# A list of its own for the last chunk's second attention pass, a transposed first expert product, and the attention bias on GpSimd

## What was changed

The second attention pass and mixture of chunk 7 get a stream of their own, `w`, so that the model may interleave them with chunk 6's. Chunks 6 and 7 take the base weights from a second place (the buffer `u`), and chunk 6's gated expert values lie in `hm` and not in `xw`. The experts' first product gives its output transposed (experts x rank on partitions, 512 tokens in the columns); the gates are spread over the ranks, turned, and multiplied in. The output projection's bias is no longer a matmul but is added to the residual on GpSimd. The values' loads are apart from the keys' and go to one buffer. The numbers of `PHASE` for `s` and `x` differ.

```diff
+    got = [("out", c, 0), ("ht", c, 0), ("ht", c, 1), ("ht", c, 2), ("ht", c, 3)] + ([("bo", c - 1)] if c else [])
...
-def x_plan():
+def x_plan(chunks):
     got = []
-    for c in range(CHUNKS):
+    for c in chunks:
...
-        got += [("hh", c), ("gh", c), ("lora", c), ("base", c, 0)]
+        early = 0 if c < CHUNKS - 2 else 4
+        got += [("hh", c)] + [("base", c, t) for t in range(early)] + [("lora", c), ("gh", c)]
         for t in range(TT):
-            got += [("fin", c, t), ("mixed", c, t)] + ([("base", c, t + 1)] if t + 1 < TT else [])
+            got += ([("base", c, t)] if t >= early else []) + [("fin", c, t), ("mixed", c, t)]
...
-WORK = {"x": 176.0, "s": 103.0, "y": 304.0}
+WORK = {"w": 176.0, "x": 176.0, "s": 103.0, "y": 304.0}
...
-    streams = {"m": m_plan(), "l": l_plan(), "x": x_plan(), "s": s_plan(), "y": y_plan()}
+    streams = {"m": m_plan(), "l": l_plan(), "x": x_plan(range(CHUNKS - 1)), "w": x_plan((CHUNKS - 1,)), "s": s_plan(), "y": y_plan()}
...
-LOOK = {'m': 0.162, 'l': 0.065, 'x': 0.046, 'y': 0.288, 's': 0.3}
+LOOK = {'w': 0.05, 'm': 0.162, 'l': 0.065, 'x': 0.046, 'y': 0.288, 's': 0.3}
...
+            def load_v(b):
+                sp.wait_ge(s.zeroed, 2)
+                if b:
+                    filled(sp, ("val", 2 * b - 1, TT - 1))
...
+                elif kind == "bo":
+                    pool.wait_ge(s.const_in, 16 * CONSTS)
+                    for c4 in range(KC):
+                        filled(pool, ("tr", c, 0, c4))
+                    for t in range(TT):
+                        ins = TTn(res[:, c % 3, t], res[:, c % 3, t], bo_b[:, :], ALU.add)
+                    ins.then_inc(s.bo_in, 1)
...
-                        V.tensor_tensor(gates, G1, each(gmax[:, :]), ALU.mult).then_inc(free_of(("lg", c)), 1)
+                        ch.link(V.tensor_tensor(gates, G1, each(gmax[:, :]), ALU.mult))
+                        V.tensor_copy(gh_of(c).rearrange("p t (e r) -> p t e r", e=EXPERTS), bcast(gates, RANK)
+                                      ).then_inc(free_of(("lg", c)), 1)
...
-                    M(dst, e64[:, :], w_dt[:, 0:512], start=True, stop=False)
-                    group(dst, [(oT[:, c4 * P:(c4 + 1) * P], wo[c4 // 2][:, c4 % 2]) for c4 in range(KC)], start=False
-                          ).then_inc(full_of(unit), 1)
-                elif kind in ("lg", "hh"):
+                    group(dst, [(oT[:, c4 * P:(c4 + 1) * P], wo[c4 // 2][:, c4 % 2]) for c4 in range(KC)]).then_inc(full_of(unit), 1)
+                elif kind == "lg":
...
+                elif kind == "hh":
+                    group(take(pe, unit), [(w_ra[:, ci, EXPERTS:RA], qT[:, ci, half * CH:(half + 1) * CH]) for ci in range(KC)]
+                          ).then_inc(full_of(unit), 1)
```

More of the change, by code:

```diff
@@ L273, in parts @@
     elif kind == "xvar":
-        part(DVE, EV + 0.2, ("woa" if i == 1 else "mixed", c, u[3]))
+        part(DVE, EV + 0.2, ("woa" if i == 1 else "mixed", c, u[3]), ("xscale", c - 1, 2, last))
         if u[3] == last:
@@ L312, in parts @@
     elif kind == "e2":
-        part(ACT_, 2.5, ("sc2", *u[1:4]), ("flip", c, i - 1, u[3]) if i else ("lora", c - 1), ("val", c, i - 2),
+        part(ACT_, 2.5, ("sc2", *u[1:4]), ("flip", c, i - 1, u[3]) if i else ("lora", c - 1) if c < CHUNKS - 1 else ("flip", c - 1, last, u[3]), ("val", c, i - 2) if i > 1 else ("val", c - 1, TT - 2 + i),
              gives=(("sc2", *u[1:4]),) if u[4] else ())
@@ L316, in parts @@
         part(PE, 0.65, ("e2", *key, 1), takes=(u,))
-        part(ACT_, EV, mine(), ("val", c, i - 1), gives=(u,))
+        part(ACT_, EV, mine(), ("val", c, i - 1) if i else ("val", c - 1, last), gives=(u,))
     elif kind == "val":
@@ L320, in parts @@
     elif kind == "on":
-        part(DVE, 1.0, ("val", *key), ("fl2", c, i - 1), gives=(("val", *key),))
+        part(DVE, 1.0, ("val", *key), ("fl2", c, i - 1) if i else ("fl2", c - 1, last), gives=(("val", *key),))
     elif kind == "fl2":
         part(PE, 0.65, ("on", *key), takes=(u,))
-        part(ACT_, EV, mine(), ("wo", c, i - 1), gives=(u,))
+        part(ACT_, EV, mine(), ("wo", c, i - 1) if i else ("wo", c - 1, last), gives=(u,))
     elif kind == "wo":
-        part(PE, 5 * MM, ("fl2", *key), takes=(u,))
+        part(PE, 4 * MM, ("fl2", *key), takes=(u,))
     elif kind == "woa":
-        part(DVE, EV, ("wo", *key), gives=(("wo", *key),))
+        part(DVE, EV, ("wo", *key), ("bo", c), gives=(("wo", *key),))
     elif kind in ("lg", "hh"):
-        part(PE, 2.5 if kind == "lg" else 3.5, ("xturn", c, last), takes=(u,))
+        part(PE, 3.6 if kind == "lg" else 4 * MM, ("xturn", c, last), takes=(u,))
     elif kind == "logits":
@@ L336, in parts @@
     elif kind == "gh":
-        part(DVE, EV, ("top2", c, 2), ("hh", c), gives=(("hh", c),))
+        part(DVE, EV, ("hh", c), ("lora", c), gives=(("hh", c),))
     elif kind == "lora":
-        part(PE, 0.65, ("gh", c), takes=(u,))
+        part(PE, 0.75, ("top2", c, 2), takes=(u,))
         part(ACT_, EV, mine(), gives=(u,))
@@ L343, in parts @@
     elif kind == "fin":
-        part(PE, MM, ("lora", c), ("base", *key))
+        part(PE, MM, ("gh", c), ("base", *key))
     elif kind == "mixed":
@@ L591, in loads @@
     got += [(kept, 2, ("kv_store", 0)), (kept + 4, 2, ("kv_load", 0)), (kept + 5, 2, ("kv_load", 1))]
+    got.append((kept + 6, 2, ("v_load", 0)))
+    for b in range(1, BATCH):
+        got.append((DONE[("val", 2 * b - 1, TT - 1)], 2, ("v_load", b)))
     for b in range(2, BATCH):
@@ L861, in load_wf @@
             def load_wf(c):
+                if c == CHUNKS - 2:
+                    filled(sp, ("out", CHUNKS - 1, TT - 1))
+                    for m in range(2):
+                        sp.dma_start(u[:, 2 * m:2 * m + 2].rearrange("p j l -> p (j l)"), A["w_qof"][4 + m]).then_inc(s.wu_in, 16)
+                    return
                 filled(sp, ("wo", c, TT - 1))
@@ L1251, in _ @@
                             emptied(act, ("val", c - 1, TT - 2 + i))
+                    if q == 0 and i == 0 and c == CHUNKS - 1:
+                        filled(act, ("flip", c - 1, TT - 1, hf))
                     for h in range(4 * q, 4 * q + 4):
@@ L1259, in _ @@
                     hf = unit[3]
-                    if hf == 0 and i:
-                        filled(act, ("val", c, i - 1))
+                    if hf == 0 and c + i:
+                        filled(act, ("val", c, i - 1) if i else ("val", c - 1, TT - 1))
                     key = ("flip", c, i, hf)
@@ L1729, in _ @@
                     dst = take(pe, unit)
-                    wide, at_ = (EXPERTS, 0) if kind == "lg" else (P, EXPERTS)
                     for t in range(TT):
                         T = TT * half + t
-                        ins = group(dst[:, t * wide:(t + 1) * wide],
-                                    [(qT[:, ci, T * P:(T + 1) * P], w_ra[:, ci, at_:at_ + wide]) for ci in range(KC)])
+                        ins = group(dst[:, t * EXPERTS:(t + 1) * EXPERTS],
+                                    [(qT[:, ci, T * P:(T + 1) * P], w_ra[:, ci, 0:EXPERTS]) for ci in range(KC)])
                     ins.then_inc(full_of(unit), 1)
+                elif kind == "hh":
+                    group(take(pe, unit), [(w_ra[:, ci, EXPERTS:RA], qT[:, ci, half * CH:(half + 1) * CH]) for ci in range(KC)]
+                          ).then_inc(full_of(unit), 1)
                 elif kind == "base":
-                    wb = x_in(pe, 2 * c + 1)
+                    if c < CHUNKS - 2:
+                        wb = x_in(pe, 2 * c + 1)
+                    else:
+                        pe.wait_ge(s.wu_in, 32)
+                        wb = [u[:, 2 * m:2 * m + 2].rearrange("p j (c d) -> p (j c) d", d=DM) for m in range(2)]
                     dst = take(pe, ("mx", c, i))
@@ L1751, in _ @@
                     if i == 0:
-                        emptied(pe, ("lora", c))
-                    M(ps[:, USE[key][0]], ghT[:, i * P:(i + 1) * P], w_b[:, :], start=False, stop=True
+                        emptied(pe, ("hh", c))
+                    M(ps[:, USE[key][0]], ghT_of(c)[:, i * P:(i + 1) * P], w_b[:, :], start=False, stop=True
                       ).then_inc(full_of(key), 1)
```

71 lines of the change are left out of this document (39 added, 32 removed).

## The program it belongs to

```python
# attention: the temperature needs statistics of all 1024 queries of a batch
scores = qk / math.sqrt(dk)
mean_sim = scores.mean(axis=(-2, -1))
max_sim = scores.max(axis=-1).mean(axis=-1)
entropy_proxy = jnp.var(softmax(scores), axis=-1, ddof=1).mean(axis=-1)
...
attn = jax.nn.softmax(qk / (2.0 * t), axis=-1)
out = jnp.einsum('bhqk,bhkd->bhqd', attn, V)
return _linear(out, Wo, bo)
# mixture
base_out = jnp.einsum('btd,od->bto', x, W) + b
gate = jax.nn.softmax(jnp.einsum('btd,ed->bte', x, R), axis=-1)
_, idx = jax.lax.top_k(gate, TOP_K)
mask = jax.nn.one_hot(idx, E, dtype=gate.dtype).sum(axis=-2)
gate = gate * mask
gate = gate / (gate.sum(axis=-1, keepdims=True) + EPS)
h = jnp.einsum('btd,erd->bter', x, A)
gh = gate[..., None] * h
lora_out = jnp.einsum('bter,eor->bto', gh, B)
```

## Baseline

| | |
|---|---|
| time, median of 3 runs | 4170.89 us |
| time of the profiled execution | 4160.77 us |
| its span | 4159.0 us |
| granted TensorE clock, mean | 0.938 |
| TensorE matmul busy | 3674.8 us (88%) |
| VectorE busy | 2519.4 us (61%) |
| ScalarE busy | 2165.4 us (52%) |
| GpSimd busy | 2441.5 us (59%) |
| last GpSimd product of the scan (L1002) begins at | 3525.9 us |
| GpSimd add of 128x512 (L1025), mean | 1266 ns |

### Its profile

The page is one execution under the profiler, slowest core; times in us unless marked ns, Lnnn a source line. Parts: engine busy times, 40 slices in busy tenths (PEclk is TensorE's granted clock), DMA queues, the critical chain, the costliest instruction groups (busy, mean ns, idle before and its releaser), DMA issues.

```text
span 4159.0 us, 36287 instructions
## 1 busy us (share of the span) xinstructions
PE 3674.8 (88%) x9984; PEld 1760.8 (42%) x9984; DVE 2519.4 (61%) x3286; ACT 2165.4 (52%) x5182; POOL 2441.5 (59%) x1069
## 2 busy tenths in 40 slices
PE   7667998899879999999989998999989998999477
PEld 3223443444334445544434345554334434554244
DVE  4884678567746886168755887158774787222211
ACT  5543544554555455565456547455466457340543
POOL 3884599559954995049963997029981998100000
PEclk9889999899989999999989999999989999999788
DMA  4433344335433442235433442125432443112000
GB/s 171 138 121 101 120 164 162 97 115 167 149 106 117 158 156 74 86 112 168 152 111 104 157 159 97 66 83 187 152 128 82 157 162 119 49 46 91 11 31 21
DMA packets 221268, 483.19 MB, mean 116 GB/s; under 512 B 31884, under 2 KB 32268, under 8 KB 220812
## 3 DMA queue, kind: packets, MB, share of 16 engines
q1 hardware_dynamic: 221068, 480.87, 35.5%
HBM read 470.82 MB, written 9.96 MB: 116 GB/s over the span
## 4 chain that ended last, share of the span: by engine, by line
PE 58%; POOL 7%; ACT 6%; DVE 6%; issue 5%; POOLq 0%; DVEq 0%; ACTq 0%
PE ps L1542 32%; PE ps L1629 7%; PE ps L1644 6%; PE ps L1589 5%; POOL hb L1002 5%; DVE hb L1339 2%; POOL hb L992 2%; PE ps L1677 2%; PE ps L1711 1%; ACT ps L1220 1%; ACT xw L1254 1%; PE ps L1723 1%; PE ps L1582 1%; PE ps L1753 1%; PE ps L1740 1%
## 5 line engine op out<-in xcount | busy, mean ns | idle before, releaser
L1002 POOL TENSOR_TENSOR hb<-hb,bc 128x1024 f32<-128x1024 f32 x512 | 1224.5, 2394 | 96.8 <-issue 53.2
L992 POOL TENSOR_TENSOR hb<-dtu,bc 128x1024 f32<-128x1024 f32 x481 | 1133.2, 2357 | 124.3 <-PE ps L1644 85.6
L1049 ACT ACTIVATE ps<-dt,a_neg 128x512 f32<-128x512 f32 x1024 | 697.3, 690 | 841.1 <-DVE hb L1339 834.8
L1542 PE MATMUL ps<-fT,wden 128*128 128x512 f32 x2304 | 1038.5, 599 | 10.0 <-DVE hm L1392 6.7
L1644 PE MATMUL ps<-hb,ident 128*128 128x512 f32 x1152 | 653.2, 668 | 255.7 <-POOL hb L1002 254.3
L1542 PEld LDWEIGHTS ps<-fT,wden 128*128 128x128 f32 x2304 | 441.1, 193 | 568.4 <-issue 568.1
L1339 DVE TENSOR_TENSOR_SCAN hb<-ps,state,hb 128x512 f32<-128x512 f32 x512 | 626.6, 1266 | 19.2 <-POOL hb L992 12.9
L1339 DVE TENSOR_TENSOR_SCAN hb<-ps,hb 128x512 f32<-128x512 f32 x512 | 593.8, 1204 | 17.0 <-POOL hb L992 12.4
L1355 DVE TENSOR_TENSOR ps<-ps,hb 128x512 f32<-128x512 f32 x448 | 311.0, 694 | 274.1 <-POOL hb L1002 273.3
L1629 PE MATMUL ps<-wden,hm 128*128 128x512 f32 x1024 | 469.7, 606 | 1.5 <-DVE res L1402 1.5
L1542 PE MATMUL ps<-xnT,wmix 128*128 128x512 f32 x1024 | 456.9, 595 | 13.8 <-ACT xnT L1073 7.8
(11 more groups left out here) (197 smaller groups left out, 3980.5 us busy)
## 6 DMA issues: line engine op xcount, KB each, us to landing
bc<-bc_dram SPq DMA_DIRECT2D x1024, 256.0 KB, 3.6
wden<-in_w SPq DMA_DIRECT2D x192, 512.0 KB, 3.6
wmix<-in_w_mix SPq DMA_DIRECT2D x96, 512.0 KB, 3.7
watt<-in_w_qof SPq DMA_DIRECT2D x32, 512.0 KB, 4.3
xm<-in_x SPq DMA_DIRECT2D x8, 1024.0 KB, 5.5
res<-in_x SPq DMA_DIRECT2D x8, 1024.0 KB, 6.9
wden<-in_w_qof SPq DMA_DIRECT2D x16, 512.0 KB, 3.6
out<-res SPq DMA_DIRECT2D x8, 1024.0 KB, 4.3
```

Of the source, the lines that this page charges most:

```text
L992: TTn(hb[:, k % 4], dtu[:, :, :], bc[:, 0, k % 3].unsqueeze(1).broadcast_to([P, 2, CH]), ALU.mult).then_inc(s.s1_ready, 1)
L1002: TTn(hb[:, k % 4], hb[:, k % 4], bc[:, 1, k % 3].unsqueeze(1).broadcast_to([P, 2, CH]), ALU.mult).then_inc(s.s3_done, 1)
L1049: A_(dst, dt[:, p % 2, jj], ACT.Exp, scale=a_neg[:, j, n:n + 1]).then_inc(full_of(key), 1)
L1542: ins = M(dst, a, b, start=start and n == 0, stop=stop and n == len(pairs) - 1)
```

## Forecast, written ahead of the run

It took TensorE as the fullest engine during the scan and latency after it as the bounds. From 4171 us it took 45 at the end (35 + 7 + 3) and 25 in chunks 0 to 5: 4101 us, range 4062 to 4138.

## Timing with the edit

Change in run time: -0.48%.

The changed kernel takes 4146.57 us (median of 11 runs, 4137.48 to 4150.93) against 4167.18 us of the kernel before, measured beside it: a ratio of 0.9952, 95% interval 0.9942 to 0.9962, or 20 us less. The profiled execution has a span of 4140.2 us at a mean granted clock of 0.94.

What follows compares the result with a forecast made beforehand.

Steps and rivals of the forecast that it cites:

- Where the kernel is bound at the end: After the scan: latency, as the single list alone keeps chunk 6's mixture (TensorE) and chunk 7's second attention pass (ScalarE) apart.
- The size of the overlap, 35 us: Chunk 6's mixture beside chunk 7's attention: 48 us between passes, less 18 of excess TensorE work, plus some 5: about 35.
- the bias products 7 more: Final attention passes: eight bias products of 0.86 us leave TensorE's output projection, 7 us off the end.
- The bias products, 0.86 us each, 25 us of them and the experts' product to be won before the end: Chunks 0 to 5: TensorE loses 41 us of work, counted as 25 us of time since the order is static.
- The experts' product, 7 us of short passes to 3.4 us of wide ones: Experts' first product on TensorE: eight wide passes replace 32 short ones, saving 3.5 us a chunk, 28 in all.
- 3 us off the very end: Last chunk: the lora no longer waits for the experts' product and the gates hide behind base products, saving 3 us.
- The rival: Scans: shifted phases and separate value loads make GpSimd wait 12 us more in seven scans, 84 us, about 4185; slower 0.02.

## Afterwards

### Why the prediction was wrong

The forecast was 4101 us, 70 less than the 4171 it started from: 45 at the end (35 from letting chunk 6's mixture and chunk 7's second attention pass overlap, 7 from the bias products there, 3 from the last chunk's order) and 25 from TensorE's shorter lists before it. The kernel became 20 us faster, 4146.6 against 4167.2. Two steps failed: the 25 us before the end came out as -4, and the 42 us of overlap and bias products as 22.

The main cause of those 20 us is the last chunk's own list. With chunk 7's pass put back into the one list, and all else of the change kept, the kernel takes 4165.2 us, a ratio to before of 1.0002 (0.9989 to 1.0014). With the own list alone, and both products as they were, it has 14 of the 20 us (4152.0, ratio 0.9966): behind the last MLP TensorE's work is the same 190 us, and 16 us of its idle time are hidden (106.7 to 90.7). In the traces all of the gain lies after the end of chunk 6's attention: 161.7 us from there to the end before, 142.6 after, and the changed kernel is 4 us late when the last MLP ends.

- **Where the kernel is bound at the end.** Right. Chunk 6's mixture (TensorE) and chunk 7's attention (ScalarE) stood one behind the other only because of the list, 105.7 us together, and now take 84.0.
- **The size of the overlap, 35 us, and with the bias products 7 more.** Too large: 21.7 us for that stretch, the bias products in it included, and 14.3 with the own list alone. The sum set the TensorE work of two windows, 75 us, against the 57 us of one, and left out the norms between attention and mixture (3990 to 4008), in which TensorE was busy for 10.2 us. TensorE was busy for 79.3 of the 105.7 us, so an overlap could hide 26.4 us of idle time at most, and 35 were forecast. With the two streams overlapped, 12.7 us idle are left of those 26.4, which the sum had at nothing. For 17 us of it chunk 6's four base products run in one block with ScalarE at 0.00 busy; but with the preference between the two lists turned round, the block only moved behind the attention, and the stretch's idle time stayed at 12.5 us. That kernel took 4137.9 us, 9 less by the medians (the intervals overlap), by 7.8 us less TensorE time for the same passes at a higher granted clock. What keeps the 12.7 us idle was not tested. The bias products in the last two attention passes were put at 7 us: put back on TensorE in an unchanged order, they made the part behind the last MLP 2.4 us longer (274.1 to 276.4).
- **The bias products, 0.86 us each, 25 us of them and the experts' product to be won before the end.** This is the step that failed most: measured, -4. The price of the product was nearly right. Put back on TensorE in an unchanged order, the 32 products cost 22 us (4168.7). But with the whole move undone and the order made anew, the kernel takes 4144.9 us, as fast as with the move (ratio 0.9958 against 0.9952, intervals of 0.0015 and 0.0010 on each side). A change of the lists or of a cost in the model remakes the order of all eight chunks, and the new order had 22 us more idle time on TensorE up to the end of the last MLP for 18 us less work. "As the order is static, I count 25" treated the order as kept, and it was not. The idle time comes with the lists and costs that have the bias on GpSimd: TensorE was idle for 377.5 us up to there before the change, 399.0 after, 376.2 with the move of the bias alone undone and 378.2 with both products as they were, though the last two have the new phases and the separate loads of the values. GpSimd's work in the adds is not the reason: with them cut away the time is 4142.0, not to be told from 4146.6, and the idle time 395.5. Nor are the shifted phases, whose return made it 4151.8. Which places in that order are to blame was seen in one scan (GpSimd idle for 6.6 and 5.2 us around a 12 us block of the logits and the experts' product) and not tested by itself; it stays open.
- **The experts' product, 7 us of short passes to 3.4 us of wide ones.** Wrong in its mechanism. Both forms stream the same 4096 columns, and the 7 us stood for a low clock where the 3.4 stood for the full one. At the full clock 32 passes of 128 columns took 3.84 us elsewhere in the kernel before, and 8 of 512 took 3.6. The product follows the logits, which have 8 columns each, and behind them the granted clock is down, whatever the form: in one chunk it was 1.00 in the 22.6 us ahead of the logits, 0.99 in the 3.6 us of them and 0.68 in the wide product, which took 5.38 us for 8 passes; there the 32 short ones, put back, took 5.45. In the last chunk it was 0.50 in the logits and the first 4.4 us of the wide product, which took 5.95. At the half clock a pass of 512 columns took 0.85 us (starts at 4101.45, 4102.30 and 4103.15) and not 0.43. The Trainium skill, TensorE: Matmul & The Clock Gate, section "Wait — 56ns, not 53.3ns?", has start-to-start times for 512 columns that double at 1.2 GHz as well; the trace agrees on the factor. Logits and product together took 86 us in eight chunks before and 89 after. With the product issued ahead of the logits it took 3.60 us where the clock was full, 64 us in eight chunks for both, though TensorE's busy time as a whole did not fall. Put back alone, the old form made the kernel 15 us slower with the same time for the products: an effect of the order made for it, all of it between the start of the last scan and the end of the last MLP.
- **3 us off the very end.** It became 2.7 us longer (55.9 to 58.6 from the end of chunk 7's attention). The gates were to hide behind the base products, but they hid already behind the experts' product: the wait for them in the kernel before was 0.94 us. TensorE's idle time in the stretch is 20.4 us before and 20.8 after; its work took longer, as the logits and the wide product took 12.8 us for 10.65, at a clock of 0.50 for most of it.
- **The rival.** A worse order in the scans was named as the strongest way to a slower kernel, with 84 us, by the shifted phases and the separate value loads. A worse order came, at about a quarter of that, but from the lists with the bias on GpSimd and not from those two. It was given a chance of 0.02 of deciding the outcome where it should have been a term of the sum.

### What to carry to other kernels

Where a program orders its instructions by a model, the price of a removed instruction is two prices: that at a fixed order, which the trace's durations gave fairly well (22 us measured for 27), and that of the remade order, which was 22 us the other way here. Forecast the stretch whose structure changes by its own waits, and give work removed elsewhere a wide range about zero. An overlap can hide no more than the idle time of the fullest engine in the whole stretch, 26.4 us for TensorE here, so read that first. When two forms of a product are compared by their times, compare them at the same granted clock and count their columns.

### What the runs showed of the hardware

- TensorE's clock can fall without the engine idling. In chunk 5, and then in chunk 3, of the changed kernel:

```profile
3610.00:3637.06 27.06, 27.06 (x64) 11.97 (x63) 0.00 (x0) 1.60 (x2) 0.00 (x0) 1.00 0.05 20
3637.06:3641.20 4.14, 4.14 (x34) 4.14 (x32) 0.00 (x0) 0.00 (x0) 0.00 (x0) 0.85 0.73 234
3641.20:3647.60 6.40, 6.40 (x10) 2.74 (x10) 5.33 (x25) 0.18 (x1) 0.00 (x0) 0.56 0.03 13
...
2740.00:2762.60 22.60, 20.31 (x59) 9.42 (x58) 14.85 (x22) 19.09 (x63) 0.00 (x0) 1.00 0.19 55
2762.60:2766.20 3.60, 3.60 (x34) 3.55 (x32) 1.29 (x2) 1.09 (x2) 0.00 (x0) 0.99 0.60 213
2766.20:2771.50 5.30, 5.30 (x10) 2.04 (x9) 4.24 (x22) 0.18 (x1) 0.00 (x0) 0.68 0.51 184
```

  In chunk 5 TensorE is busy without a break, 27.1 us at the full clock, then 4.1 us with the 8-column passes of the logits at a mean of 0.85, then 6.4 us with the wide product at 0.56. In chunk 3 it is busy for 3.60 of 3.60 us with the 8-column passes at a granted clock of 0.99, and the 5.3 us behind them, just as full, have 0.68. Such figures are means of the full level (2.4 GHz) and the half one (1.2 GHz). In the last chunk the clock was already at the half level in the transposes, after TensorE had been idle for 7.3 us. The Trainium skill, TensorE: Matmul & The Clock Gate, section "HAM oscillation — how this bites in real kernels", tells of such falls behind waits in which the array idles; the last chunk's agrees with it, and chunk 5's came with no wait ahead of it.
- 32 passes of 8 columns took 3.6 us at full clock, 0.11 us each, and 6.9 us at the half clock. The 32 weight loads beside them fill the same time, 3.55 of 3.60 us and 6.85 of 6.90. So the loads look like what paces them; no run tested that by itself.
- GpSimd added 128x512 in 1270 ns a piece between scans, 40 us in all, and the kernel's time could not tell.
